# Three 64-column matmuls into one accumulator in place of one of 192 columns, in a decayed neighbour layer

**Profile.** How to read it: one execution, slowest core, us unless ns; L and a number is a source line. 1 busy time by engine, 2 the same in 40 slices (tenths; PEclk the granted TensorE clock), 3 DMA queues, 4 the chain that set the end, 5 groups by cost and what they waited for, 6 DMA issues and landing times.

```text
span 243.2 us, 7496 instructions
## 1 busy us (share of the span) xinstructions
PE 222.2 (91%) x2452; PEld 180.1 (74%) x2452; DVE 213.2 (88%) x578; ACT 168.4 (69%) x286; POOL 45.1 (19%) x67
## 2 busy tenths in 40 slices
PE   7677989399999799999999799999999799999992
PEld 2565856288888488888888488888887588888882
DVE  5989989968988988888889988888889988898895
ACT  3458765267777677777777577777778577777771
POOL 6477089800000600000000700000001500000000
PEclk9999999989999999999999999999999999999999
DMA  5999999929999999999999989999999999999301
GB/s 136 301 351 286 350 357 335 304 59 322 351 349 277 310 273 342 319 342 347 344 344 258 315 259 335 336 341 339 352 342 268 297 279 335 339 341 342 109 3 43
DMA packets 71771, 70.75 MB, mean 291 GB/s; under 512 B 5501, under 2 KB 71293, under 8 KB 71757
## 3 DMA queue, kind: packets, MB, share of 16 engines
q1 hardware_dynamic: 71053, 68.67, 91.6%
q0 software_dynamic: 544, 1.87, 2.1%
q10 hardware_dynamic: 160, 0.03, 0.1%
HBM read 69.52 MB, written 1.05 MB: 290 GB/s over the span
## 4 chain that ended last, share of the span: by engine, by line
PE 77%; DVE 11%; DMA 5%; issue 4%; ACT 2%; DVEq 0%; ACTq 0%; SPq 0%
PE acc_ps L614 31%; PE tr_ps L593 22%; PE cnt_ps L603 21%; DVE mask_t L406 5%; DMA adj_sb<-in_adj 5%; DVE mask_t L395 2%; PE acc_ps L550 2%; ACT wts L356 2%; DVE out_sb L539 1%; PE cnt_ps L600 1%; DVE stat L426 1%; PE cnt_ps L563 0%; DVE stat L438 0%; DVE sp L187 0%; DVE sp L183 0%
## 5 line engine op out<-in xcount | busy, mean ns | idle before, releaser
L356 ACT ACTIVATE wts<-cnt_ps 128x512 int16<-128x512 f32 x256 | 152.7, 597 | 58.1 <-PE cnt_ps L603 57.7
L395 DVE TENSOR_SCALAR mask_t<-tr_ps 128x512 bf16<-128x512 bf16 x260 | 109.6, 422 | 22.7 <-PE tr_ps L593 5.8
L614 PE MATMUL acc_ps<-sp,wts 128*128 128x192 bf16 (+1 forms) x1024 | 127.1, 247 | 0.4
L593 PEld LDWEIGHTS tr_ps<-ident_h,adj_sb 128*128 128x128 bf16 x1072 | 82.6, 98 | 34.1 <-DVE mask_t L395 1.5
L603 PE MATMUL cnt_ps<-mask_t,cnt_w 128*128 128x512 bf16 x256 | 97.9, 382 | 10.6 <-DVE mask_t L406 10.5
L593 PE MATMUL tr_ps<-ident_h,adj_sb 128*128 128x128 bf16 x1072 | 103.9, 220 | 2.1 <-DVE mask_t L395 1.3
L406 DVE TENSOR_SCALAR mask_t<-wts 1x512 bf16<-1x512 int16 x248 | 85.9, 346 | 0.3
L614 PEld LDWEIGHTS acc_ps<-sp,wts 128*128 128x128 bf16 x1024 | 81.8, 98 | 1.2 <-DVE acc_sb L519 0.9
L603 PEld LDWEIGHTS cnt_ps<-mask_t,cnt_w 128*128 128x128 bf16 x256 | 25.1, 98 | 15.7 <-DVE mask_t L406 15.5
L300 POOL TENSOR_TENSOR out_sb<-acc_sb,xb 128x512 f32 x3 | 3.8, 1259 | 129.2 <-ACT acc_sb L381 129.2
L300 POOL TENSOR_TENSOR out_sb<-acc_sb,out_sb 128x512 f32 x6 | 7.6, 1267 | 0.9
(11 more groups left out here) (65 smaller groups left out, 65.2 us busy)
## 6 DMA issues: line engine op xcount, KB each, us to landing
adj_sb<-in_adj SPq DMA_DIRECT2D x60, 1020.0 KB, 6.4
adj_sb<-in_adj SPq DMA_DIRECT2D x4, 1144.0 KB, 6.7
xb<-in_x POOLq DMA_DIRECT2D x1, 1024.0 KB, 11.5
out_x<-out_sb POOLq DMA_DIRECT2D x3, 256.0 KB, 2.7
xs<-in_x SPq DMA_DIRECT2D x2, 224.0 KB, 2.8
xs<-in_x SPq DMA_DIRECT2D x1, 448.0 KB, 3.9
out_x<-out_sb SPq DMA_DIRECT2D x2, 128.0 KB, 1.8
xs<-in_x SPq DMA_DIRECT2D x2, 30.0 KB, 2.7
```

Source lines behind the costliest of these rows:

```text
L356: act.activation(dst[:, cols].bitcast(I16), cnt_ps[0:dst.shape[0], g], ACT.Relu).then_inc(wts_ready, 1)
L395: return dve.tensor_scalar(dst[0:rows, g * GR:(g + 1) * GR], tr_ps[g][0:rows, 0:GR], 0.0, None, ALU.not_equal)
L593: last = pe.transpose(tr_ps[g][:, i * P:(i + 1) * P], words[:, :, 1], ident_h[:])
L614: last = pe.matmul(acc_ps[:, i // 2, (i % 2) * W3:(i % 2 + 1) * W3], lhs, rhs, start=first and i % 2 == 0, stop=True, skip_group_check=True)
```

**Old kernel.**

- time, median of 3 runs: 246.06 us (246.06, 248.43, 245.33)
- span of the profiled execution: 243.2 us
- TensorE matmuls busy: 222.2 us (91%), 2,452 instructions
- TensorE weight loads busy: 180.1 us (74%), 2,452 instructions
- VectorE busy: 213.2 us (88%)
- ScalarE busy: 168.4 us (69%)
- GpSimd busy: 45.1 us (19%)
- moved by DMA: 70.75 MB, mean 291 GB/s

**Computes.**

```python
def _L0_gnn_ref(input, adj, weight, bias):
    support = input @ weight
    mask = (adj != 0).astype(support.dtype)
    rank = jnp.cumsum(mask, axis=1)
    deg = rank[:, -1:]
    k = jnp.minimum(deg, float(MAX_NEIGH))        # MAX_NEIGH = 100
    pos = rank - (deg - k)
    w = mask * jnp.where(pos > 0, DECAY ** (k - pos), 0.0)   # DECAY = 0.5
    return w @ support + bias

h = jnp.maximum(_layernorm(x, axis=-1), 0.0)
x = x + _L0_gnn_ref(h, adj, L0_gnn_weight, L0_gnn_bias)
```

**Modification.** The three parts of a support vector are three matmuls of 64 columns with the same weights, which add into the same 64 columns of the accumulator. The accumulator takes 256 columns of one bank for each group, where it took 384 columns of each of two banks. The copies and additions behind it handle one part where they handled three.

```diff
@@ -84,7 +84,7 @@
         sq = sb("sq", [P, ALL, D], F32)
         h_t = sb("h_t", [P, 2, LB // 2, P], F32)
         sup = sb("sup", [P, ALL, D], F32)
-        acc_sb = sb("acc_sb", [P, TILES, PARTS, D], F32)
+        acc_sb = sb("acc_sb", [P, TILES * D], F32)
         out_sb = sb("out_sb", [P, XT * D], F32)
         stat = sb("stat", [P, 8, ALL], F32)
         bias_sb = sb("bias_sb", [P, D], F32)
@@ -222,7 +222,7 @@
 
             for g in range(GROUPS):
                 t0 = (SUPERS - 1) * TILES + g * GT
-                sp_.wait_ge(last_sum, GROUPS * (PARTS - 1) + g + 1)
+                sp_.wait_ge(last_sum, g + 1)
                 sp_.dma_start(out[N - ROWS:N, :].rearrange("(p t) d -> p t d", p=P)[:, g * GT:(g + 1) * GT],
                               out_sb[:, t0 * D:(t0 + GT) * D].rearrange("p (t d) -> p t d", d=D)
                               ).then_inc(last_out_landed, 16)
@@ -291,17 +291,12 @@
                 pool.wait_ge(acc_read[0], s + 1)
                 pool.wait_ge(acc_read[1], s + 1)
                 pool.nop(nofuse=True)
-                rows = out_sb[:, bass.ds(col0, TILES * D)].rearrange("p (t d) -> p t d", d=D)
-                for k in range(PARTS):
-                    other = xb[:, bass.ds(col0, TILES * D)].rearrange("p (t d) -> p t d", d=D) if k == 0 else rows
-                    if k:
-                        pool.wait_ge(pool_sum, s * PARTS + k + 1)
-                        pool.nop(nofuse=True)
-                    pool.tensor_tensor(rows, acc_sb[:, :, k], other, ALU.add).then_inc(pool_sum, 1)
-                pool.wait_ge(pool_sum, s * PARTS + PARTS + 1)
+                here = bass.ds(col0, TILES * D)
+                pool.tensor_tensor(out_sb[:, here], acc_sb[:], xb[:, here], ALU.add).then_inc(pool_sum, 1)
+                pool.wait_ge(pool_sum, s + 2)
                 pool.nop(nofuse=True)
-                pool.dma_start(out[bass.ds(row0, ROWS), :].rearrange("(p t) d -> p t d", p=P), rows
-                               ).then_inc(out_landed, 16)
+                pool.dma_start(out[bass.ds(row0, ROWS), :].rearrange("(p t) d -> p t d", p=P),
+                               out_sb[:, here].rearrange("p (t d) -> p t d", d=D)).then_inc(out_landed, 16)
             pool.wait_ge(out_landed, 16 * (SUPERS - 1))
 
         @block.scalar
@@ -377,9 +372,8 @@
                     if t == 0:
 
                         act.wait_ge(product_done[1], s + 1)
-                        act.wait_ge(pool_sum, s * PARTS + 1)
-                        act.copy(acc_sb[:, GT:TILES].rearrange("p (a t) k d -> p a (t k d)", a=2),
-                                 acc_ps[:, 2:4, 0:2 * W3]).then_inc(acc_read[1], 1)
+                        act.wait_ge(pool_sum, s + 1)
+                        act.copy(acc_sb[:, GT * D:TILES * D], acc_ps[:, 1, 0:GT * D]).then_inc(acc_read[1], 1)
             rest_of_row((SUPERS - 1) * STEPS)
 
         @block.vector
@@ -515,28 +509,17 @@
                         if t == 0 and g == 0:
 
                             dve.wait_ge(product_done[0], s + 1)
-                            dve.wait_ge(pool_sum, s * PARTS + 1)
-                            dve.tensor_copy(acc_sb[:, 0:GT].rearrange("p (a t) k d -> p a (t k d)", a=2),
-                                            acc_ps[:, 0:2, 0:2 * W3]).then_inc(acc_read[0], 1)
+                            dve.wait_ge(pool_sum, s + 1)
+                            dve.tensor_copy(acc_sb[:, 0:GT * D], acc_ps[:, 0, 0:GT * D]).then_inc(acc_read[0], 1)
             rest_of_row((SUPERS - 1) * STEPS)
 
             dve.wait_ge(xb_ready, 1)
-            for k in range(PARTS):
-                for g in range(GROUPS):
-                    t0 = (SUPERS - 1) * TILES + g * GT
-                    cols = slice(t0 * D, (t0 + GT) * D)
-                    half = out_sb[:, cols].rearrange("p (a t d) -> p a t d", a=2, d=D)
-                    part = acc_ps[:, 2 * g:2 * g + 2, 0:2 * W3].rearrange("p a (t k d) -> p a t k d", t=2, d=D
-                                                                         )[:, :, :, k]
-                    if k == 0:
-
-                        dve.wait_ge(product_done[g], SUPERS)
-                        other = xb[:, cols].rearrange("p (a t d) -> p a t d", a=2, d=D)
-                    else:
-
-                        dve.wait_ge(last_sum, GROUPS * (k - 1) + g + 1)
-                        other = half
-                    dve.tensor_tensor(half, part, other, ALU.add).then_inc(last_sum, 1)
+            for g in range(GROUPS):
+                t0 = (SUPERS - 1) * TILES + g * GT
+                cols = slice(t0 * D, (t0 + GT) * D)
+
+                dve.wait_ge(product_done[g], SUPERS)
+                dve.tensor_tensor(out_sb[:, cols], acc_ps[:, g, 0:GT * D], xb[:, cols], ALU.add).then_inc(last_sum, 1)
 
         @block.tensor
         def _(pe):
@@ -605,14 +588,12 @@
                 mm.then_inc(counted, 1)
 
             def product(b, t, g, first=False):
-
-                for i in range(g * GT, (g + 1) * GT):
-                    if t is None:
-                        lhs, rhs = wts_tail[:, i * P:(i + 1) * P], sp[:, b]
-                    else:
-                        lhs, rhs = wts[:, t % 2, i * P:(i + 1) * P], sp[:, b]
-                    last = pe.matmul(acc_ps[:, i // 2, (i % 2) * W3:(i % 2 + 1) * W3], lhs, rhs,
-                                     start=first and i % 2 == 0, stop=True, skip_group_check=True)
+                for i in range(GT):
+                    cols = slice((g * GT + i) * P, (g * GT + i + 1) * P)
+                    lhs = wts_tail[:, cols] if t is None else wts[:, t % 2, cols]
+                    for k in range(PARTS):
+                        last = pe.matmul(acc_ps[:, g, i * D:(i + 1) * D], lhs, sp[:, b, k * D:(k + 1) * D],
+                                         start=first and i == 0 and k == 0, stop=True, skip_group_check=True)
                 return last
 
             def first_transposes(t):
```

**Forecast.** The prediction took TensorE's own matmuls to bound the steady part of a row. From 246 us it added 17 us for pairs of load and matmul and took off 3 us of small gains: 260 us, range 247 to 295 us.

**Outcome.** New time over old: 1.0763, so slower.

The changed kernel takes 265.48 us (median of 4 runs, 264.55 to 265.71) where the kernel before, run beside it, took 246.94 us: the ratio is 1.0763, with a 95% interval of 1.0689 to 1.0837. It is slower by 7.6%.

What follows compares the result with a forecast made beforehand.

Steps and rivals of the forecast that it cites:

- TensorE sets the pace in the steady part of a row: Steady part of a row: only TensorE's own matmuls in the chain, 0.77 us a group; VectorE needs about 0.70 us.
- A pair of load and 64-column matmul takes 0.033 us, 17 us in all: Products on TensorE: 12 pairs take 0.40 us, 0.066 us more in each of 264 groups, 17 us.
- the part that scales is small: Weight loads: records of 98 ns bf16 and 191 ns float32 mean the scaling bf16 part is small against the fixed part.
- The strongest way to no slowdown: Products on TensorE: loads hide wholly behind 64 columns, 264 x 0.02 = 5 us, less 3 us of gains, 248 us.
- Small gains of 3 us, the additions on GpSimd off the path: Copies and additions: fewer end additions and smaller accumulator copies give back 3 us; GpSimd's additions give nothing.
- the 1.5 us expected: End of the kernel: six additions of 0.415 us become two, saving about 1.5 us.
- the wait for the copies, 0.9 us: Accumulator copies move a third of their 768 columns; TensorE's wait for them was 0.9 us over three rows.

**Why the prediction was right in direction and time, and wrong about the cause.**

**Main cause.** The kernel became slower because TensorE's loop over supers (passes over 1,024 of the 4,096 rows) grew from about 900 to about 1,700 matmul and load instructions, and at each of its two jumps back TensorE then stood idle for lack of instructions: 4.11 and 2.05 us at the first jump, 4.94 and 1.47 us at the second, 12.6 us in all, and after each hole it ran at 1.2 GHz (granted 0.50) for some groups, 1.49 us for each instead of 0.79 us. Together about 9 us were lost at each jump. With the loop written out and nothing else altered, the changed kernel took 246.32 us instead of 265.48 us, the same as the kernel before (ratio 1.0007, interval 0.997 to 1.0043). Cutting the products alone, without adding into the same columns, gave 269.77 us with the same waits; cutting them in two, some 1,300 instructions, gave 250.39 us (one execution) without them. The traces show the loop being brought in again: over both jumps, from 90 to 200 us, the kernel before takes no packet from the instruction queue, and the changed kernel 16 packets, 0.26 MB.

**"TensorE sets the pace in the steady part of a row": right.** The chain there is TensorE's own matmuls, 0.77 us for a group before and 0.79 us after.

**"A pair of load and 64-column matmul takes 0.033 us, 17 us in all": wrong, and this is the step that failed.** Twelve pairs took 0.35 us, 0.029 us each. That is what 64 columns and the fixed 0.002 us cost by the trace of the kernel before, so the loads hid wholly; the term is 264 x 0.02 = 5.3 us. The prediction took records of 98 ns for a bf16 load and 191 ns for a float32 one to mean that the part that scales is small; the ratio is almost two, so by these figures nearly all of the record scales with the bytes, and that reading said nothing for or against hiding. The strongest way to no slowdown that the prediction named, loads hidden behind 64 columns, was therefore the truth in the steady part. The Trainium skill, "TensorE: Matmul & The Clock Gate", section "Back-to-back issue gap", gives N/2.4 + 2.5 ns for an isolated matmul of N columns at the full clock, 29 ns for 64, and says that this is too little at small N for a stream of pairs of load and matmul. Here the stream of pairs itself kept 29 ns: the trace agrees with the formula, not with that restriction.

**"Small gains of 3 us, the additions on GpSimd off the path": too low by more than half.** At the end of the kernel two additions of about 0.42 us stand where six stood, which gave back 1.3 us (4.5 us from the last count to the end instead of 5.8 us), near the 1.5 us expected. The ends of the first three supers gave 5.5 us, where the prediction had only the wait for the copies, 0.9 us. There VectorE's copy takes 404 ns instead of 947 ns, and GpSimd makes one addition instead of three; within each addition, nine of nine before and three of three after, one of VectorE's writes takes 1.12 to 1.16 us instead of 0.28 us, and TensorE waits for it. So the additions did lie on the path, through VectorE. That the addition slows the write is read from where the two stand; no run took the additions away alone.

**What was left out.** The prediction counted the additional instructions only as loads to be hidden, and not as length of a loop. Without the jumps the sum of its terms as measured is 246.06 + 5.3 - 6.8 = 244.6 us, and the run with the loop written out took 246.32 us; of the 1.8 us between them a wait of 0.99 us for instructions is a part. The jumps add the other 19 us. The predicted 260 us lay near the 265.48 us by luck: 12 us too much for the pairs and 4 us too little for the gains stood in for 19 us at the jumps.

**Partly shown:** what the holes consist of. One packet of the instruction queue goes with each of the four waits: the four start near 94.5, 98.7, 157.7 and 161.2 us, and TensorE works again 2.4 to 3.0 us after each start. So the second wait, after a single group, ends with the next packet. Queueing behind the matrix doesn't explain that one, as the DMA engines were nearly idle then (a share of 0.06 from 98.9 to 101.2 us). They were full during the longer waits (1.08 from 93.5 to 97.4 us), where the packet started 1 to 2 us after TensorE had run dry; whether the matrix delayed it there, and what the 2.4 to 3.0 us are made of, stays open.

**What to carry to other kernels.**

When a change multiplies an engine's instructions inside a hardware loop, count the instructions of the whole loop body, and look in the trace for waits for "issue" right after the jump back, and for packets of the instruction queue over a jump: here nothing was lost at 900 and 1,300 instructions, and 19 us at 1,700, over just two jumps. Writing out a loop of three passes took the loss away and cost nothing measurable where there was none (ratio 1.0029, interval 0.9993 to 1.0065). An idle hole on TensorE is dearer than its length: about 6 us of waiting at a jump lost 9 us, since the clock fell to 1.2 GHz behind it.

**What the runs showed of the hardware that was not expected.**

A weight load of 128 x 128 bf16 with a record of 98 ns is hidden behind a 64-column matmul: 12 pairs in 0.35 us. The record's duration says little about the rate. And three matmuls running that add into the same 64 accumulator columns keep the rate of three to separate columns: both took 0.35 us for twelve. While GpSimd made an addition of 1.26 us, a write of VectorE that otherwise took 0.28 us took 1.12 to 1.16 us, each time.
